# A decoder layer with routed experts on one core: norm statistics spread two sequences ahead, a later gate product, later expert loads, tables and pads prepared beside the scatters

## What was changed

Four edits.

1. **Norm statistics.** `stats1` at (0, 6), which did all of a sequence's statistics one sequence ahead, becomes three jobs two sequences ahead in the third group: `stats1` at (2, 3) does L770 for two of the four row tiles, `stats2` at (2, 6) for the other two, `stats3` at (2, 7) does L774 and L777. Only sequence 0 keeps the old place, as `stats0` in turn -1. This holds in both attention stages.
2. **Gate product.** `gt0` moves from (1, 1) to (1, 4), and the DVE steps behind it move along, so that they end within (2, 2) as before.
3. **Expert loads.** The loads of experts 0 and 1 move from the end of group 1 to the end of group 2 of the last sequence and wait for the landing of all its row pieces (`rows_in`) in place of the parts' stores.
4. **Table and pads.** The tile numbers are made by POOL in its setup, so DVE's table waits for the setup alone, and the zero row is made ahead of the last eight puts (`make_pads`, at group 1 of turn 9) in place of behind them.

```diff
-    (0, 6): [("stats1", 1, None)],
+    (0, 6): [("stats0", 1, None)],
...
-    (2, 3): [("mt1", 0, 1)],
+    (2, 3): [("mt1", 0, 1), ("stats1", 2, None)],
     (2, 5): [("k0", 1, 1), ("q1", 1, 0)],
+    (2, 6): [("stats2", 2, None)],
+    (2, 7): [("stats3", 2, None)],
...
-    (1, 1): [("gt0", -2, 0)],
-    (1, 2): [("logits", -2, None)],
...
+    (1, 4): [("gt0", -2, 0)],
+    (1, 5): [("logits", -2, None)],
...
+    (2, 0): [("chosen", -2, None), ("denom", -2, None)],
...
-                if 0 <= c + off < NSEQ:
+                if 0 <= c + off < NSEQ and (job != "stats0" or c == -1):
...
-                    if (c, g) == (NSEQ - 1, 1):
+                    if (c, g) == (NSEQ - 1, 2):
                         act.wait_ge(misc_full[1], turns.before(c - 1, "v1") + 1)
-                        for half in range(2):
-                            act.wait_ge(parts_out[(NSEQ - 1) % 2][half], NSEQ // 2 * 32)
+                        for rows in rows_in:
+                            act.wait_ge(rows, NSEQ * (16 * 2 * len(QROWS)))
                         load_expert(0)
                         load_expert(1)
...
-                    dve.wait_ge(pads_made, 3)
+                    dve.wait_ge(made, MADE_ALL)
...
+                elif job == "stats2":
+                    ln_stats_of(b, xt, 1)
+                elif job == "stats3":
+                    ln_stats_end(b, 0)
...
+                def make_pads():
+                    pool.wait_ge(misc_free[0], turns.before(NSEQ, "ut3") + 1)
+                    pool.memset(pad_row, 0.0).then_inc(pads_made, 1)
...
                     for g, row, key, pvg in slots(c, kind):
+                        if (c, g) == (NSEQ + 1, 1):
+                            make_pads()
```

More of the change, by code:

```diff
@@ L201 @@
     (1, 0): [("rt1", -2, 1)],
-    (1, 1): [("gt0", -2, 0)],
-    (1, 2): [("logits", -2, None)],
-    (1, 3): [("top", -2, None)],
-    (1, 4): [("top_at", -2, None)],
-    (1, 5): [("expert_of", -2, None)],
-    (1, 6): [("one_hot", -2, None), ("ratio", -2, None), ("w3", -2, None)],
-    (1, 7): [("chosen", -2, None)],
-    (1, 10): [("denom", -2, None)],
-    (2, 0): [("first", -2, None)],
-    (2, 1): [("second", -2, None)],
-    (2, 2): [("scaled", -2, None)],
+    (1, 4): [("gt0", -2, 0)],
+    (1, 5): [("logits", -2, None)],
+    (1, 6): [("top", -2, None), ("w3", -2, None)],
+    (1, 7): [("top_at", -2, None)],
+    (1, 8): [("expert_of", -2, None)],
+    (1, 9): [("ratio", -2, None)],
+    (1, 10): [("one_hot", -2, None)],
+    (2, 0): [("chosen", -2, None), ("denom", -2, None)],
+    (2, 1): [("first", -2, None)],
+    (2, 2): [("second", -2, None), ("scaled", -2, None)],
     (2, 3): [("dense", -2, None)],
@@ L767, in ln_stats, with ln_stats_of, ln_stats_end @@
                 def ln_stats(b, n, src):
+                    ln_stats_of(b, src, 0)
+                    ln_stats_of(b, src, 1)
+                    ln_stats_end(b, n)
+                def ln_stats_of(b, src, half):
+                    for t in range(2 * half, 2 * half + 2):
+                        ins = dve.bn_stats(stats[:, t, :], src(t))
+                    if half == 1:
+                        ins.then_inc(ln_steps, 1)
+                def ln_stats_end(b, n):
                     base = b * LN_ALL + n * 4
-                    for t in range(TT):
-                        ins = dve.bn_stats(stats[:, t, :], src(t))
-                    ins.then_inc(ln_steps, 1)
                     wait_apart(dve, ln_steps, base + 1, passed["dve"])
@@ L991, in body @@
                                     max_to_parts(b, int(job[2]))
+                                elif job == "stats0":
+                                    if first:
+                                        wait_apart(dve, x_in[0], 16, passed["dve"])
+                                    ln_stats(b, 0, xt)
                                 elif job == "stats1":
                                     if first:
-                                        wait_apart(dve, x_in[1 - parity], (b - (1 - parity)) * 8 + 16, passed["dve"])
-                                    ln_stats(b, 0, xt)
+                                        wait_apart(dve, x_in[b % 2], (b // 2 + 1) * 16, passed["dve"])
+                                    ln_stats_of(b, xt, 0)
+                                elif job == "stats2":
+                                    ln_stats_of(b, xt, 1)
+                                elif job == "stats3":
+                                    ln_stats_end(b, 0)
                                 elif job == "norm1" and kind == PRO:
@@ L1043, in _ @@
                     pool.memset(ones_bf[:], 1.0).then_inc(made, 1)
+                    pool.iota(route["tile_expert"][:], pattern=[[1, MT + 1]], base=0, channel_multiplier=0)
                     pool.iota(y_sb[:, :, PLACE].bitcast(I32), pattern=[[P, NT]], base=0, channel_multiplier=1).then_inc(made, 1)
@@ L1063, in route_job @@
                                                 in_=rows_of(b)[:, t, :], in_offset=None).then_inc(scattered[b % 2], 16)
+                def make_pads():
+                    pool.wait_ge(misc_free[0], turns.before(NSEQ, "ut3") + 1)
+                    pool.memset(pad_row, 0.0).then_inc(pads_made, 1)
+                    pool.wait_ge(pads_made, 1)
+                    pool.iota(pad_row[:, PLACE:PLACE + 1].bitcast(I32), pattern=[[0, 1]], base=NT * P, channel_multiplier=1).then_inc(pads_made, 1)
                 def body(c, kind, parity):
                     for g, row, key, pvg in slots(c, kind):
+                        if (c, g) == (NSEQ + 1, 1):
+                            make_pads()
                         for step in range(NU):
@@ L1121, in _ @@
                 if not first:
-                    pool.wait_ge(misc_free[0], turns.before(NSEQ, "ut3") + 1)
-                    pool.memset(pad_row, 0.0).then_inc(pads_made, 1)
-                    pool.wait_ge(pads_made, 1)
-                    pool.iota(pad_row[:, PLACE:PLACE + 1].bitcast(I32), pattern=[[0, 1]], base=NT * P, channel_multiplier=1).then_inc(pads_made, 1)
-                    pool.iota(route["tile_expert"][:], pattern=[[1, MT + 1]], base=0, channel_multiplier=0).then_inc(pads_made, 1)
                     for i in range(2):
```

## The program it belongs to

```python
x = x + self_attention(layernorm(x))        # 16 heads of 16, causal
x = x + cross_attention(layernorm(x), ctx)  # one head of 256, no mask
h = layernorm(x, ln1_scale, ln1_shift)      # the ffn block
x = x + attention(h, wq, wk, wv, wo, bo)    # 16 heads of 16, causal
h = layernorm(x, ln2_scale, ln2_shift)
score = h @ gate_w                          # 4096 tokens x 8 experts
top2, idx = top_k(score, 2)                 # weights: softmax(top2)
x = x + sum_k p_k * (silu(h @ w1[e_k]) * (h @ w2[e_k])) @ w3[e_k]   # 256 -> 512 -> 256
```

## The kernel as it stood

| | |
|---|---|
| runs | 1664.54 us median of 3 (1663.66 to 1668.94) |
| profiled execution | 1666.99 us, span 1665.2 us |
| PE, PEld busy | 1465.2 us (88%), 1009.9 us (61%) |
| DVE, ACT, POOL busy | 938.7 (56%), 800.1 (48%), 668.8 (40%) us |
| mean granted PE clock | 0.944 |
| self attention (0 to 470) | PE 420.73 busy of 470.00, DVE 309.21, clock 0.97 |
| cross attention (470 to 684) | PE 195.36 of 214.00, clock 0.96 |
| ffn attention and routing (684 to 1240) | PE 466.02 of 556.00, DVE 369.70, POOL 291.68, clock 0.90 |
| experts (1240 to 1665) | PE 383.12 of 425.00, clock 0.97 |

### Profiler output for the unedited kernel

How to read it: one execution, slowest core, us unless ns; L and a number is a source line. 1 busy time by engine, 2 the same in 40 slices (tenths; PEclk the granted TensorE clock), 3 DMA queues, 4 the chain that set the end, 5 groups by cost and what they waited for, 6 DMA issues and landing times. The chain is left out here.

```text
span 1665.2 us, 30755 instructions
## 1 busy us (share of the span) xinstructions
PE 1465.2 (88%) x9786; PEld 1009.9 (61%) x9787; DVE 938.7 (56%) x2169; ACT 800.1 (48%) x1625; POOL 668.8 (40%) x708
## 2 busy tenths in 40 slices
PE   3899999999969999779999999997729999999994
PEld 2555565555448888645565555553327787888873
DVE  2777767776537777467778877775322222222221
ACT  1366556566725555326556555554414443444431
POOL 3353545444213323345565666553322232323321
PEclk9799999999979999779999999998859999999997
DMA  7432333223024353333343343344562323233234
GB/s 139 150 99 87 99 98 97 77 90 100 26 73 148 131 166 133 121 115 107 109 127 112 114 132 121 107 128 161 199 253 33 51 48 48 45 51 49 47 51 121
DMA packets 175506, 173.29 MB, mean 104 GB/s; under 512 B 47776, under 2 KB 159776, under 8 KB 174240
## 3 DMA queue, kind: packets, MB, share of 16 engines
q1 hardware_dynamic: 151168, 133.09, 26.5%
q0 software_dynamic: 13296, 18.00, 6.1%
q10 hardware_dynamic: 10928, 20.73, 3.7%
HBM read 105.73 MB, written 70.20 MB: 106 GB/s over the span
## 5 line engine op out<-in xcount | busy, mean ns | idle before, releaser
L976 DVE TENSOR_REDUCE ffn_maxes<-ffn_row 128x1 f32<-128x384 f32 (+3 forms) x352 | 216.3, 635 | 99.3 <-PE ffn_row L500 98.0
L976 DVE TENSOR_REDUCE self_maxes<-self_row 128x1 f32<-128x384 f32 (+3 forms) x352 | 213.1, 637 | 96.2 <-PE self_row L500 93.4
L672 ACT ACTIVATE ffn_probs<-ffn_key 128x512 f32<-128x512 f32 (+1 forms) x352 | 187.3, 558 | 125.5 <-PE ffn_key L512 122.1
L1658 POOL DMA_INDIRECT result_rows<-y_sb,expert_meta x71 | 114.9, 1619 | 300.3 <-DVE y_sb L1755 263.5
L672 ACT ACTIVATE self_probs<-self_key 128x512 f32<-128x512 f32 (+1 forms) x352 | 186.2, 558 | 100.1 <-PE self_key L512 96.6
L497 PE MATMUL ffn_row<-k_rows,ffn_q_rows 96*128 96x384 bf16 (+3 forms) x512 | 134.5, 316 | 31.1 <-DMA k_rows<-ffn_parts 17.7
L497 PE MATMUL self_row<-k_rows,self_q_rows 96*128 96x384 bf16 (+3 forms) x512 | 133.0, 313 | 20.4 <-DVE self_maxes L976 12.0
L1075 POOL TENSOR_SCALAR_AFFINE_SELECT self_probs<-self_probs 128x512 f32<-128x512 f32 x128 | 80.5, 635 | 165.0 <-ACT self_probs L672 165.0
L1721 ACT ACTIVATE y_sb<-expert_ht 128x512 f32<-128x512 f32 x71 | 42.5, 598 | 207.5 <-PE expert_ht L1684 207.5
L1710 PE MATMUL expert_out<-x_sb,y_sb 128*128 x568 | 134.2, 379 | 0.8 <-ACT y_sb L1721 0.8
L512 PE MATMUL ffn_key<-ffn_q_rows,k_rows 98*128 98x256 bf16 (+3 forms) x512 | 130.4, 308 | 2.9 <-DMA ffn_q_rows<-ffn_max 1.6
(11 more groups left out here) (319 smaller groups left out, 3452.3 us busy)
## 6 DMA issues: line engine op xcount, KB each, us to landing
split_weights<-y_sb SPq DMA_DIRECT2D x64, 256.0 KB, 2.6
hidden_w<-split_weights ACTq DMA_DIRECT2D x8, 2048.0 KB, 15.5
self_q_rows<-self_parts SPq DMA_DIRECT2D x192, 64.0 KB, 2.3
k_rows<-self_parts SPq DMA_DIRECT2D x192, 64.0 KB, 2.3
ffn_q_rows<-ffn_parts SPq DMA_DIRECT2D x192, 64.0 KB, 2.3
k_rows<-ffn_parts SPq DMA_DIRECT2D x192, 64.0 KB, 2.3
y_sb<-sorted_rows SPq DMA_DIRECT2D x71, 128.0 KB, 2.1
y_sb<-in_L_ffn_w_dram SPq DMA_DIRECT2D x32, 256.0 KB, 3.3
```

The lines of the kernel that those rows point to most:

```text
L672: act.activation(probs[g % 2][:, at:at + len(heads) * n], key_ps[(u + g) % 2][:, 0:len(heads) * n], ACT.Exp, scale=DK ** -0.5).then_inc(ex ...
L976: dve.tensor_reduce(maxes[g % 2][:, heads[0]:heads[-1] + 1, qt], row_ps[step % ROW_BANKS][:, 0:len(heads) * n].rearrange("p (h n) -> p h n ...
L1658: pool.indirect_dma_start(out=result_dram, out_offset=bass.IndirectOffsetOnAxis(ap=meta[k][:, 0:1].bitcast(U32), axis=0), in_=result[k], i ...
```

## Timing with the edit

New time over old: 0.9842, so faster.

The change takes 1639.32 us (median of 4, 1637.75 to 1642.09) against 1665.52 us before on the same chip (1663.66 to 1668.94): ratio 0.9842, 95% interval 0.9821 to 0.9864, so 26 us faster. The forecast was 1632, with the range 1617 to 1648. On another chip the same program, run again at the end of the study, took 1628.50 against 1661.22, ratio 0.9808 (0.9782 to 0.9834). A profile scatters too: the expert tiles, which no edit touches, take from 415.1 to 425.0 us (from their first matmul to the end) in the fourteen profiles of this study.

What follows compares the result with a forecast made beforehand. PE, busy 88% of the span, was taken to lose time waiting or at lower clock, mostly in ffn attention. Gains 6.5 + 6.7 + 4.4 + 13.1 + 1.9 = 32.6 us off the 1664.54 median gave 1632 us, range 1617 to 1648.

Steps and rivals of the forecast that it cites:

- Statistics, self stage: Self attention: first groups of sequences 1 to 6 gain 8.9 us, third groups lose 2.4; net 6.5 us (0 to 8.9).
- Statistics and gate product, ffn stage: Ffn attention: shorter first and second groups, 6.4 us lost in third groups of sequences 2 to 5; net 6.7 us gained.
- the last sequence's 0.7: Ffn sequence 7: only the gate product's part gains there, taken as 0.7 us.
- Clock: Second ffn groups: two half-clock stretches vanish once PE's wait at the gate product goes; 4.4 us gained (0 to 4.5).
- Expert loads: Last ffn sequence: wait for row pieces goes, 1.3 us stall comes at key scores; net 13.1 us gained (9.9 to 14.4).
- Rival 2: Last ffn sequence: loads delay the third group's maxima instead, costing 9.3 us, not 1.3; 1640 us in all; chance 0.10.
- Table and pads: Barrier ahead of the experts: ends at 1238.4 with POOL's drain instead of 1240.4; 1.9 us gained, up to 5.6.
- Rival 1: Third groups: the statistics' tail collides with POOL, stalls at upper bounds, clock falls stay; 1647 us; chance 0.20.
- Rival 3: All twelve third groups: each stall drops the clock, 2.2 us a fall; 1673 us, slower; chance 0.07.
- the half clock between 860 and 1100: Sign in the ffn stage of the changed profile: no half clock between 860 and 1100.
- the key scores waited 3.20 us and not at most 2: Sign in the last ffn sequence: row-piece wait gone, and PE waits at most 2 us at the key scores.
- the barrier came no nearer to the puts: Sign ahead of the experts: the barrier stands some 2 us nearer to the last scatter.

Runs made afterwards that it cites:

- again: The changed kernel itself, unaltered, run on another chip against the kernel before: 1628.50 us against 1661.22, ratio 0.9808.
- p2_gate: The kernel before with only the gate product's edit (`gt0` and the steps behind it): 1658.80 us, ratio 0.9974.

## Afterwards

### Why the prediction held, and where it did not

- **Statistics, self stage:** 6.5 forecast, 6.3 measured. The first groups fall to 9.01 and the third ones rise by 0.4, as summed. Two things were not in the sum and cancel, which is luck: the second groups are 0.3 us shorter in the sequences 2 to 6, and sequence 0 is 1.8 us longer (45.67 to 47.45), where its third group waits 1.31 us for DVE at the end. The 1.8 is one execution's: in `again` the same sequence takes 45.64.
- **Statistics and gate product, ffn stage:** 6.7 forecast with 0.7 of it in the last sequence, so 6.0; sequences 0 to 6 gave 10.2, of which the clock's difference is 1.3 (4.5 lost before, 2 x 1.6 after), so 8.9. The first groups gained 0.7 to 0.9 and the second 0.9 where the clock holds, against 1.9 together in the forecast; the third groups lost 1.25, against 1.6; sequence 0 gained 4.2, not 1.8. There the forecast had the stall alone; 3.2 us came from its second group, which ran at the lower level behind the stall before and mostly does not after. The sum had put that at nothing.
- **Clock: failed.** 4.4 forecast, 1.3 measured. The step "Both fall where PE had just waited at the gate product. With the wait gone I expect the clock to hold" is wrong for this wait of 0.67 us: with it gone the clock fell in five of five sequences of `p2_gate` and two of five in the profile after (and in the last sequence, which cost another 1.0), each time behind the gate product itself, with PE busy throughout. It is right for the longer waits: behind the 2.19 us of sequence 0 before, and around the end of every wait of 3.2 to 3.5 us at the last sequence's key scores, in eight profiles, the clock was at its lower level.
- **Expert loads:** 13.1 and the last sequence's 0.7 forecast, 12.3 measured. The wait for row pieces went as expected. The stall at the key scores is 3.20 us, in the bounds of 0 and 4.5, not 1.3. Rival 2's mechanism is there at about half its size: the store took 7.1 us, not 13.8, and the load back behind it 4.2, not 1.5. By the rule of the Trainium skill ("DMA: Bandwidth & Descriptors", section "Queues, rings and completion order"), that a DMA engine takes turns between queues, the store is slowed and not held until the loads have landed; the trace agrees as far as the second load goes: the store was back by 1135.15, while that load landed at 1139.41. The first load had landed before it, at 1132.98, and no run shows the store ahead of the first.
- **What the sum left out:** the stretch from the key scores to the puts, +3.7 us, by the clock.
- **Table and pads: failed.** 1.9 forecast, -0.3 measured. "The drain starts when the last scatter has landed, which nothing here moves" is the wrong step: the stores beside the scatters moved that landing 2 us. The 1.8 us won between drain and barrier (2.0 to 0.2) went there.
- **Rival 1** came only in small: the stalls in the third groups were 0.4 and 1.25 us, not 1.5 and 2.2. In the self stage the collision is there, 0.2 us in each of the six third groups, which may be half of the 0.4; once, in the ffn prologue, L786 took 0.97 us beside a pass of 1.16 that had begun 0.22 earlier. In the routing sequences L786 came first, by 0.03 us, and took 0.17, so their 1.25 us are not this. By the rule of the Trainium skill ("SBUF — State Buffer", section "SBUF: two separate sides") the first comer keeps the shared ports; the trace agrees: POOL's cast from 121.76 to 122.37 came first and L786 ended at 122.40, while at 899.17 L786 came first and was not held.
- **Rival 3** did not come: no third group of a routing sequence had the clock fall, in any profile.
- **Signs.** Of those named, three failed: the half clock between 860 and 1100 came twice, the key scores waited 3.20 us and not at most 2, and the barrier came no nearer to the puts.

The time lies in the range, though a quarter of the forecast gain is missing and its terms missed in both directions: clock (3.1), loads (1.5), tail (2.2) and the stretch ahead of the puts (3.7) cost 10.5 us against it, the ffn groups (above all the clock in sequence 0) brought 2.9 back, and 32.6 became the 24.8 of the profiled execution. That these misses partly cancel is luck.

### What to carry to other kernels

Moving work off a critical stretch pays what the stretch shows without it (here 10.50 against 9.01 us), and costs where it lands whatever exceeds that place's gap; look for the gap with the room, two units or a whole group further on, before settling. The two background loads had a victim at either place, row pieces or maxima: ask which small transfers are issued behind such loads and needed first, and split the loads around them. Stores put beside the scatters saved nothing here, because the end waits for both. And the clock's low stretches differ between executions of one program: before a few us are put down to an edit, look whether the same stretch differs as much between kernels that share it.

### What the runs showed of the hardware

In second ffn groups the clock fell to its lower level 0.5 to 2.0 us behind the end of the gate product, in 31 of 84 such groups, with PE busy 4.00 of 4.00 us in the seven stretches shown; waits of 0.67 us there did not decide it. At the last sequence's key scores it was low around the end of each wait of 3.2 to 3.5 us. Executions of one program differ by up to 8.6 us (1627.20 to 1635.84 in `again`), with the mean clock between 0.957 and 0.951. An 8 KB store took 7.1 us beside two loads of 2 MB, 5.9 with one in front, and 1.4 with none (1094.89 to 1096.24, after). A DVE instruction of 0.17 us took 0.37 or 0.97 when a POOL pass had begun just before it. POOL's drain at the barrier ahead of the experts took 5.295 us in every kernel, whatever the order of the scatters and stores ahead of it.
